# A graph convolution whose 16 edge tiles a turn are split 12 gathered and 4 taken instead of 11 and 5, with attributes and masks in four buffers instead of three

## The chip, the core and the metric

The program runs on one core of a Trainium2 chip. The metric is the device time of the whole program in microseconds (us). Nothing runs on the other cores. The engines are called here as the profile calls them: PE (TensorE: matmuls, with PEld for the loads of its stationary operand), DVE (VectorE), ACT (ScalarE), POOL (GpSimd), and SP (SyncE), which only issues DMAs.

## What is computed

A chain of graph layers over 3125 nodes with 96 features and 53125 edges sorted by destination. The change touches only the second layer, two edge convolutions with a segment maximum:

```python
def _egnn_conv(x, src, dst, edge_attr, W_msg, W_edge, W_root, b):
    msg = x[src] @ W_msg + edge_attr @ W_edge
    agg = jax.ops.segment_max(msg, dst, num_segments=x.shape[0])
    agg = jnp.where(jnp.isneginf(agg), 0.0, agg)
    return agg + x @ W_root + b
...
c1 = jax.nn.leaky_relu(_egnn_conv(X, src, dst, edge_attr, W1_msg, W1_edge, W1_root, b1))
c2 = jax.nn.leaky_relu(_egnn_conv(c1, src, dst, edge_attr, W2_msg, W2_edge, W2_root, b2))
```

Before it stand a normalized adjacency's build and two hops, behind it sixteen hops, then two graph convolutions with a graph norm.

## The kernel before

`edge_conv` is called twice, once for each convolution. The product `x @ W_msg` is already there for every node, in two f16 halves of 96 columns: in HBM as `messages` (`y_d`) and in SBUF as `rows` (`y`). What is left is to fetch, for each edge, the row of its source node, turn it so that features lie on partitions, add the edge's attributes times `W_edge`, and take a running maximum along the edges.

The edges are cut into tiles of 128 (`ET`), 16 tiles make a turn (`IT`), and there are 26 turns (`N_IT`). A turn has four groups of four tiles (`GT`); a group is one PSUM bank and one scan. There are two ways to fetch a tile's 128 rows:

- **Gathered** tiles, the first `FROM_POOL` of a turn: POOL issues one indirect DMA for each tile (the loop that ends at line 1246), which reads the rows of `messages` into `gathered`, a buffer for two turns. A helper, `room`, holds a gather back until the buffer's earlier use is over and until PE has got a certain way into the turn before.
- **Taken** tiles, the rest (`TAKEN`): PE multiplies one-hot matrices with `rows`. The 3125 nodes are 25 blocks of 125, so each taken tile costs 25 matmuls of 192 columns (`take`, line 1276), in 8 chunks of 3 or 4 blocks (`CHUNKS`). The one-hots of a block are made by DVE for all taken tiles at once (`one_hots`, line 1342), from source numbers that SP loads and ACT offsets (line 1395). ACT brings the taken rows from PSUM to `evacuated` (line 1402).

Each engine has its instructions in an order written out by hand and runs them in that order. PE's turn is: messages of a group (the attribute matmul of 512 columns at line 1255, then a wait for the group's rows, then two matmuls for each tile at 1264 and 1265), two chunks of takes for the turn ahead, and the four transposes of a scanned group (line 1303). The wait for gathered rows stands between line 1255 and line 1264, and everything behind it on PE waits too. DVE alternates one scan (line 1352) with two chunks of one-hots. ACT copies transposed groups out (line 1410) and issues their stores. SP loads attributes (line 1201) and masks (line 1203) `AHEAD` groups ahead, in as many buffers.

POOL starts its gathers as soon as the phase begins. PE first has to take the whole of turn 0 (`takes(0, ...)`), so POOL is ahead of it by something over a turn at the start. Behind a convolution all engines meet at a barrier; then POOL fetches one row for each node from the stored running maxima (line 1452).

Of the kernel before, what the change touches and what calls it, by code (L numbers as in the profile page):

```python
# [57 lines left out]
GT = 4  # L58
GW = GT * ET
IT = 16  # L60
N_IT = NE_T // IT
FROM_POOL = 11
CHUNKS = tuple(range(3 * h, 3 * h + 3) for h in range(7)) + (range(21, 25),)
NC = len(CHUNKS)
SLOTS = (0, 3, 6, 9)
RING = 13
ACCS = 4
AHEAD = 3
AE = 4 * 32
HP = 80  # L70
NPREP = 50
# [17 lines left out]
@contextmanager  # L89
def phase_semaphores(nc):  # L90

    made = []

    def sem(name):
        made.append(nc.alloc_semaphore(name=name))
        return made[-1]

    yield sem

    nc.clear_and_free_semaphores(made)  # L100
    nc.all_engine_barrier()


def build(nc, x, src, dst, src_cols, ea_t, w, out):
    top = ExitStack()
    with top:
# [36 lines left out]
        with ExitStack() as s1:  # L143
# [3 lines left out]
            with ExitStack() as st:  # L147
                hs = hop_state(ctx, st, "l0", teleports=False)
                stored = hops(ctx, "l0", hs, xs, 1.0, 0.0, 2, norm=xs, out=xs_d, halves=AttrHalves(ctx, st, "l0a"), later=True)
            node_product(ctx, "c1w", xs, "W1_msg", "W1_root", "b1", y16=y, parked=stored)  # L150
        edge_conv(ctx, "c1", "W1_edge", y, ends=True)
        with ExitStack() as st:
            c1 = st.enter_context(nc.sbuf_tensor("c1", [128, T, F], F32))
            conv = ConvResult(ctx, st, "c1r", c1)
            node_product(ctx, "c2w", c1[0:P, :, :], "W2_msg", "W2_root", "b2", y16=y, conv=conv)
        edge_conv(ctx, "c2", "W2_edge", y)
        xs = keep("x_state_back", [P, T, F], F32)
        with ExitStack() as st:
# [982 lines left out]
def edge_conv(c, tag, w_edge, y, ends=False):  # L1141
# [4 lines left out]
    idx_all = c["idx_all"]  # L1146
    TAKEN = IT - FROM_POOL
    TE = TAKEN * ET
# [2 lines left out]
    LEFT = E - (EP - GW)  # L1151
    LEFT_TAKEN = E - (EP - TE)

    by_dma = [list(range(g * GT, min(g * GT + GT, FROM_POOL))) for g in range(-(-FROM_POOL // GT))]
    from_dma = [min(GT, max(0, FROM_POOL - g * GT)) for g in range(GT)]
    with ExitStack() as st:
        sem = st.enter_context(phase_semaphores(nc))

        def sb(name, shape, dt):
            return st.enter_context(nc.sbuf_tensor(f"{tag}_{name}", shape, dt))  # L1160
        gat = sb("gathered", [ET, 2, FROM_POOL, 2 * F], F16)
        tak = sb("evacuated", [ET, TAKEN, 2 * F], F16)
        scanned = sb("scanned", [F, 2, GW], F32)
        attr = sb("attr", [AE, AHEAD, GW], F16)
        mk = sb("mask", [F, AHEAD, GW], BF16)
        back = sb("back", [ET, 2, GT * F], F32)
# [8 lines left out]
        tr = st.enter_context(nc.psum_tensor(f"{tag}_tr", [128, 2, BANK], F32))  # L1175
        s_w, s_wf, s_we, s_init, s_zero, s_msg, s_scan, s_tr, s_back, s_srcs, s_off, s_hot, s_took, s_pair, s_evac = (
            sem(f"{tag}_{n}") for n in ("w", "wf", "we", "init", "zero", "msg", "scan", "tr", "back", "srcs", "off", "hot", "took", "pair", "evac"))
        s_gat = [[sem(f"{tag}_gat{k}_{g}") for g in range(len(by_dma))] for k in range(2)]
        none = tak[0:1, 0, :].bitcast(F32) if ends else None
        s_none = sem(f"{tag}_none")  # L1180
        s_ea, s_mk = ([sem(f"{tag}_{n}{k}") for k in range(AHEAD)] for n in ("ea", "mk"))
        s_st = [sem(f"{tag}_st{k}") for k in range(2)]
# [4 lines left out]
        with nc.Block() as block:  # L1187
            @block.sync
            def _(sp):
                def load_srcs(i, width):  # L1190
                    sp.wait_ge(s_off, i + 1)
                    at_edge = (i * IT + FROM_POOL) * ET
                    sp.dma_start(srcs[:, 0:width], c["src_d"][:, at_edge:at_edge + width]
                                 .to_broadcast([128, width])).then_inc(s_srcs, 16)

                def load_group(i, g, width):
                    n = i * GT + g
                    k = n % AHEAD
                    sp.wait_ge(s_msg, n + 1 + GT - AHEAD)
                    for q in (0, AE // 2):  # L1200
                        sp.dma_start(attr[q:q + AE // 2, k, 0:width], halves_v[:, n * GW:n * GW + width]).then_inc(s_ea[k], 16)
                    sp.wait_ge(s_scan, n + 1 + GT - AHEAD)
                    sp.dma_start(mk[:, k, 0:width], c["mask_d"][:, n * GW:n * GW + width].to_broadcast([F, width])).then_inc(s_mk[k], 16)
# [14 lines left out]
            @block.gpsimd  # L1218
            def _(pool):
                for s in (s_msg, s_scan, s_tr, s_back):  # L1220
                    pool.sem_inc(s, GT)
                pool.sem_inc(s_off, 1)
                for s in s_st:
                    pool.sem_inc(s, 16)
                pool.iota(lane[:, :], pattern=[[0, 1]], base=0, channel_multiplier=-1,
                          allow_small_or_imprecise_dtypes=True).then_inc(s_init, 1)

                def room(i, j):

                    step, late = divmod(j, 3)  # L1230
                    if late == 0:
                        pool.wait_ge(s_msg, (i + 1) * GT + step + 1)
                    else:
                        pool.wait_ge(s_took, (i + 1) * (NC - 1) + 2 * step + late)

                for i in range(N_IT):
                    for g, tiles in enumerate(by_dma):
                        for j in tiles:
                            if i >= 2:
                                if j % GT == 0:  # L1240
                                    pool.wait_ge(s_msg, (i - 1) * GT + g + 1)
                                room(i - 2, j)
                            pool.indirect_dma_start(  # L1243
                                out=gat[:, i % 2, j, :], out_offset=None, in_=c["y_d"],
                                in_offset=bass.IndirectOffsetOnAxis(ap=idx_all[:, i * IT + j:i * IT + j + 1], axis=0),
                            ).then_inc(s_gat[i % 2][g], 16)

            @block.tensor
            def _(pe):
                def messages(i, g):  # L1250
                    n = i * GT + g
                    k = g % 2
                    pe.wait_ge(s_scan, n + (GT - 1))
                    pe.wait_ge(s_ea[n % AHEAD], 32 * (n // AHEAD) + 32)
                    pe.matmul(msg[0:F, k, :], we[:, :], attr[:, n % AHEAD, :], start=True, stop=False)
                    if from_dma[g]:
                        pe.wait_ge(s_gat[i % 2][g], 16 * from_dma[g] * (i // 2 + 1))
                    if from_dma[g] < GT:
                        pe.wait_ge(s_evac, NB * (i + 1))
                    for j in range(GT):  # L1260
                        t = g * GT + j
                        to = msg[0:F, k, j * ET:(j + 1) * ET]
                        row = gat[:, i % 2, t, :] if t < FROM_POOL else tak[:, t - FROM_POOL, :]
                        pe.matmul(to, row[:, 0:F], ident16[:, :], start=False, stop=False)
                        last = pe.matmul(to, row[:, F:2 * F], ident16[:, :], start=False, stop=(j == GT - 1))  # L1265
                    last.then_inc(s_msg, 1)
# [273 lines left out]
```

## Time and profile before

| | us |
|---|---|
| median of 3 runs | 2127.17 (2126.82 to 2127.77) |
| profiled execution, its time | 2124.36 |
| profiled execution, its span | 2122.5 |
| first gather of convolution 1 / first row fetch behind it | 259.98 / 649.30 |
| first gather of convolution 2 / first row fetch behind it | 696.57 / 1085.46 |

All times inside a run are counted from the start of its span. The two convolutions together last 778 us from the first gather to the first row fetch behind, a little over a third of the span. The profiled execution is 2.8 us below the median of the timed runs.

### The profile page before, as it was taken

The numbers are of one execution on the slowest core, as the hardware profiler recorded it, in microseconds if no ns is written. First come the engines' busy times: TensorE is split into PE (matmuls) and PEld (weight loads), VectorE is DVE, ScalarE is ACT, GpSimd is POOL, SyncE is SP. The second block draws the span as 40 slices with busy tenths as digits, with TensorE's granted clock in tenths as the row PEclk, the third lists the DMA queues.
The fourth block names the chain that finished last, engine by engine and source line by source line (L and its number), as shares of the span: only waits on it lengthen the run. The fifth ranks groups of instructions, "written<-read, shape, count | busy, mean of one in ns | idle before, by whom it ended". The sixth has DMA issues, their size and how long they took to land. (4 is left out here: it accounts for less than half of the span.)

```text
span 2122.5 us, 55791 instructions
## 1 busy us (share of the span) xinstructions
PE 1905.3 (90%) x22813; PEld 1865.4 (88%) x22813; DVE 1274.5 (60%) x3480; ACT 670.2 (32%) x1913; POOL 730.8 (34%) x756
## 2 busy tenths in 40 slices
PE   4579699999994799999936999999999999999968
PEld 3579599999993799999936999999999999999958
DVE  8956488888873688888855444444344444446335
ACT  6833322222222122222212333332323233334134
POOL 2467277777754677777740000000000000000000
PEclk9899899999996899999967999999999999999979
DMA  3034456666653566666640000000000000000001
GB/s 81 1 88 135 115 141 175 169 168 173 176 159 101 129 172 175 169 168 177 170 120 6 2 2 2 2 2 2 2 2 2 2 2 2 2 2 2 1 3 24
DMA packets 150816, 160.33 MB, mean 76 GB/s; under 512 B 43421, under 2 KB 139288, under 8 KB 150561
## 3 DMA queue, kind: packets, MB, share of 16 engines
q1 hardware_dynamic: 98169, 80.74, 14.4%
q0 software_dynamic: 20464, 32.18, 8.3%
q10 hardware_dynamic: 31928, 43.84, 5.7%
q8 instruction: 180, 2.95, 0.6%
q14 instruction: 75, 0.61, 0.1%
HBM read 100.90 MB, written 55.75 MB: 74 GB/s over the span
## 5 line engine op out<-in xcount | busy, mean ns | idle before, releaser
L1243 POOL DMA_INDIRECT c_gathered<-messages,idx_all x572 | 556.1, 972 | 174.8 <-issue 146.5
L1276 PE MATMUL c_taken<-rows,c_hot 125*128 125x192 f16 x6500 | 572.7, 247 | 25.8 <-DVE c_hot L1342 25.8
L1276 PEld LDWEIGHTS c_taken<-rows,c_hot 125*128 125x128 f16 x6500 | 536.9, 98 | 26.8 <-issue 26.4
L820 PE MATMUL l_ps<-rows,counts 125*128 125x192 f16 x5625 | 469.8, 248 | 56.1 <-DVE rows L889 56.1
L820 PEld LDWEIGHTS l_ps<-rows,counts 125*128 125x128 f16 x5625 | 467.8, 98 | 57.0 <-issue 56.4
L820 PE MATMUL l_ps<-l_u,counts 125*128 125x192 f16 x5625 | 465.5, 246 | 0.0
L820 PEld LDWEIGHTS l_ps<-l_u,counts 125*128 125x128 f16 x5625 | 464.2, 98 | 0.0
L1342 DVE TENSOR_SCALAR c_hot<-c_offset_srcs 125x640 f16<-125x640 f16 x1300 | 376.1, 345 | 99.3 <-PE c_taken L1276 88.0
L906 DVE SCALAR_TENSOR_TENSOR l_uf<-l_ps,l_cf,l_wide 125x96 f32<-125x96 f32 x400 | 127.1, 318 | 333.4 <-ACT l_wide L857 333.4
L1352 DVE TENSOR_TENSOR_SCAN c_scanned<-c_mask,c_scanned,c_msg 96x512 f32<-96x512 bf16 x208 | 265.1, 1274 | 35.6 <-PE c_msg L1265 29.1
L857 ACT ACTIVATE l_wide<-l_ps,l_cl 125x96 f32<-125x96 f32 x400 | 136.0, 340 | 311.8 <-PE l_ps L820 306.5
L1410 ACT ACTIVATE c_back<-c_tr 128x384 f32<-128x384 f32 x208 | 102.0, 490 | 400.0 <-PE c_tr L1303 398.2
L820 PE MATMUL g_ps<-rows,counts 125*128 125x192 f16 x1250 | 107.3, 251 | 11.1 <-DVE rows L889 11.1
L820 PEld LDWEIGHTS g_ps<-rows,counts 125*128 125x128 f16 x1250 | 106.4, 100 | 12.0 <-issue 11.5
L913 DVE SCALAR_TENSOR_TENSOR l_u<-l_u,l_uf 125x96 f16<-125x96 f16 x225 | 64.5, 286 | 80.2 <-ACT l_u L863 80.2
L910 DVE TENSOR_TENSOR l_uf<-l_uf,l_wide 125x96 f32<-125x96 f32 x400 | 103.1, 258 | 13.6
L863 ACT ACTIVATE l_u<-l_uf 125x96 f16<-125x96 f32 x225 | 63.6, 283 | 147.5 <-DVE l_uf L910 135.4
L1303 PE MATMUL c_tr<-ident,c_scanned 96*128 96x96 f32 x832 | 103.7, 246 | 4.2 <-DVE c_scanned L1352 4.2
L1402 ACT ACTIVATE c_evacuated<-c_taken 128x384 f16<-128x384 f32 x156 | 62.5, 435 | 114.2 <-PE c_taken L1276 100.2
L863 ACT ACTIVATE rows<-l_uf 125x96 f16<-125x96 f32 x175 | 49.5, 283 | 118.4 <-DVE l_uf L910 118.4
L1303 PEld LDWEIGHTS c_tr<-ident,c_scanned 96*128 96x128 f32 x832 | 81.3, 141 | 5.2 <-ACT c_back L1410 5.2
L458 PE MATMUL count_ps<-b_hot,b_low 125*128 125x125 f16 x625 | 53.1, 238 | 34.3 <-DVE b_hot L567 33.9
(252 smaller groups left out, 1606.0 us busy)
## 6 DMA issues: line engine op xcount, KB each, us to landing
running_max<-c_back ACTq DMA_DIRECT2D x208, 192.0 KB
c_attr<-attr_halves SPq DMA_DIRECT2D x412, 64.0 KB
c_mask<-segment_mask SPq DMA_DIRECT2D x206, 96.0 KB
c_gathered<-messages,idx_all POOLq DMA_INDIRECT x572
c_srcs<-sources SPq DMA_DIRECT2D x50, 160.0 KB
l0a_raw<-in_ea_t SPq DMA_DIRECT2D x50, 132.8 KB
attr_halves<-l0a_hi SPq DMA_DIRECT2D x50, 66.4 KB, 2.0
attr_halves<-l0a_lo SPq DMA_DIRECT2D x50, 66.4 KB, 2.1
```

What stands on the lines that cost most here:

```text
L820: return pe.matmul(ps[:, t % HB, 0:2 * F], at[:, k, t * P:t * P + 128], u[hop % 2][:, k, :], start=(k == 0), stop=(k == T - 1), skip_group ...
L857: act.activation(clo[:, b, :], ps[0:P, b, F:2 * F], ACT.Copy, scale=cl[:, t:t + 1]).then_inc(s_clo, 1)
L863: act.activation(u[(hop + 1) % 2][:, t, 0:F], uf[:, t, :], ACT.Copy, scale=1.0 / LO).then_inc(s_hi, 1)
L906: v.scalar_tensor_tensor(uf[:, t, :], ps[0:P, b, 0:F], cf[:, t:t + 1], clo[:, b, :], ALU.mult, ALU.add).then_inc(s_w, 1)
L910: v.tensor_tensor(uf[:, t, :], uf[:, t, :], xa[:, t, :], ALU.add).then_inc(s_uf, 1)
L913: v.scalar_tensor_tensor(u[(hop + 1) % 2][:, t, F:2 * F], u[(hop + 1) % 2][:, t, 0:F], -LO, uf[:, t, :], ALU.mult, ALU.add).then_inc(s_u, 1)
L1243: pool.indirect_dma_start(out=gat[:, i % 2, j, :], out_offset=None, in_=c["y_d"], in_offset=bass.IndirectOffsetOnAxis(ap=idx_all[:, i * IT ...
L1276: return pe.matmul(acc[:, (NB * i + j // 2) % ACCS, j % 2 * (2 * F):(j % 2 + 1) * (2 * F)], hot[:, slot + k, j * ET:(j + 1) * ET], y[:, t, :],
L1303: last = pe.transpose(tr[0:ET, g % 2, j * F:(j + 1) * F], scanned[0:F, g % 2, j * ET:(j + 1) * ET], ident[0:F, 0:F])
L1342: last = v.tensor_scalar(hot[:, SLOTS[h % len(SLOTS)] + k, :], off[:, :], float(t * P - SRC_MID), None, ALU.is_equal)
L1352: v.tensor_tensor_scan(scanned[0:F, k, :], mk[:, n % AHEAD, :], msg[0:F, k, :], scanned[0:F, 1 - k, GW - 1:GW], ALU.add, ALU.max).then_inc ...
L1410: act.activation(back[:, g % 2, :], tr[0:ET, g % 2, 0:GT * F], ACT.Copy, scale=1.0 / YS).then_inc(s_back, 1)
```

## The change

`FROM_POOL` goes from 11 to 12, so 12 tiles of a turn are gathered and 4 are taken, and groups 0 to 2 are gathered whole while group 3 is taken whole. `AHEAD` goes from 3 to 4, so attributes and masks have four buffers and SP may load each a group earlier. The rest follows: sizes that depend on `TAKEN` shrink by a fifth, the list of tiles for each group becomes a plain range, and `room` asks for nothing where the chunk it would wait for doesn't exist (tile 11).

```diff
-FROM_POOL = 11
+FROM_POOL = 12
...
-AHEAD = 3
+AHEAD = 4
...
-    by_dma = [list(range(g * GT, min(g * GT + GT, FROM_POOL))) for g in range(-(-FROM_POOL // GT))]
-    from_dma = [min(GT, max(0, FROM_POOL - g * GT)) for g in range(GT)]
+    GG = FROM_POOL // GT
...
                     if late == 0:
                         pool.wait_ge(s_msg, (i + 1) * GT + step + 1)
-                    else:
+                    elif 2 * step + late < NC:
                         pool.wait_ge(s_took, (i + 1) * (NC - 1) + 2 * step + late)
...
-                    for g, tiles in enumerate(by_dma):
-                        for j in tiles:
+                    for g in range(GG):
+                        for j in range(g * GT, g * GT + GT):
...
-                    if from_dma[g]:
-                        pe.wait_ge(s_gat[i % 2][g], 16 * from_dma[g] * (i // 2 + 1))
-                    if from_dma[g] < GT:
+                    if g < GG:
+                        pe.wait_ge(s_gat[i % 2][g], 16 * GT * (i // 2 + 1))
+                    else:
                         pe.wait_ge(s_evac, NB * (i + 1))
```

PE, the messages of group 2 of the first turn and the takes behind them, before (a row is line, operation, output, inputs, output shape, and how many stand in a row; `c_` stands for either convolution):

```order
L1255 MATMUL c_msg<-c_attr,c_we 96x512
L1264 MATMUL c_msg<-ident,c_gathered 96x128
L1265 MATMUL c_msg<-ident,c_gathered 96x128
L1264 MATMUL c_msg<-ident,c_gathered 96x128
L1265 MATMUL c_msg<-ident,c_gathered 96x128
L1264 MATMUL c_msg<-ident,c_gathered 96x128
L1265 MATMUL c_msg<-ident,c_gathered 96x128
L1264 MATMUL c_msg<-ident,c_evacuated 96x128
L1265 MATMUL c_msg<-ident,c_evacuated 96x128
L1276 MATMUL c_taken<-rows,c_hot 128x192 x30
L1303 MATMUL c_tr<-ident,c_scanned 128x96 x4
```

and the same place in the changed kernel (its lines are one lower):

```order
L1254 MATMUL c_msg<-c_attr,c_we 96x512
L1263 MATMUL c_msg<-ident,c_gathered 96x128
L1264 MATMUL c_msg<-ident,c_gathered 96x128
L1263 MATMUL c_msg<-ident,c_gathered 96x128
L1264 MATMUL c_msg<-ident,c_gathered 96x128
L1263 MATMUL c_msg<-ident,c_gathered 96x128
L1264 MATMUL c_msg<-ident,c_gathered 96x128
L1263 MATMUL c_msg<-ident,c_gathered 96x128
L1264 MATMUL c_msg<-ident,c_gathered 96x128
L1275 MATMUL c_taken<-rows,c_hot 128x192 x24
L1302 MATMUL c_tr<-ident,c_scanned 128x96 x4
```

The fourth tile of the group comes from the gather, and 24 matmuls of takes stand where 30 did (28 where 35 did in the last two chunks of a turn). Nothing changes its place.

POOL, the whole of a convolution:

```order
-L1218 UNCONDITIONAL_BRANCH
-L1225 IOTA c_lane 125x1
-L1243 DMA c_gathered<-messages,idx_all 128x192 x286
-L1187 UNCONDITIONAL_BRANCH
+L1217 UNCONDITIONAL_BRANCH
+L1224 IOTA c_lane 125x1
+L1242 DMA c_gathered<-messages,idx_all 128x192 x312
+L1186 UNCONDITIONAL_BRANCH
```

POOL issues 312 gathers of 128 rows instead of 286, one behind another, with nothing else between them. On DVE the scans and the count of one-hots stay, and each one-hot has 512 columns instead of 640.

## Rows read from the trace of the kernel before

**Rows 1.** The page: busy time and share of the span, engine by engine.

```profile
PE 1905.3 (90%) x22813; PEld 1865.4 (88%) x22813; DVE 1274.5 (60%) x3480; ACT 670.2 (32%) x1913; POOL 730.8 (34%) x756
```

**Rows 2.** Busy time in a stretch of one turn (us, instructions, clock).

```profile
core 0: us, PE busy (x) PEld busy (x) DVE busy (x) ACT busy (x) POOL busy (x), PEclk, DMA share, GB/s
844.35:858.66 14.31, 14.31 (x180) 13.94 (x179) 12.54 (x29) 3.99 (x9) 10.96 (x12) 1.00 0.61 164
```

**Rows 3.** PE in order of time within that turn: start, duration, instruction.

```profile
844.43 0.38 PE L1255 MATMUL c_msg<-c_attr,c_we 128*96 128x512 f16 x1
845.10 2.64 PE L1276 MATMUL c_taken<-rows,c_hot 125*128 125x192 f16 x30
847.57 0.50 PE L1303 MATMUL c_tr<-ident,c_scanned 96*128 96x96 f32 x4
847.90 0.38 PE L1255 MATMUL c_msg<-c_attr,c_we 128*96 128x512 f16 x1
```

**Rows 4.** Busy time with gathered rows in each convolution: PE, PEld, POOL.

```profile
259.90:624.90 365.00, 41.75 (x536) 39.89 (x536) 277.75 (x286) 0.99 0.63 165
696.50:1062.10 365.60, 41.74 (x536) 39.88 (x536) 278.35 (x286) 0.99 0.64 166
```

**Rows 5.** POOL's waits ahead of gathers, convolution 1: total, times, longest (us).

```profile
POOL c_gathered L1243 <- issue: 75.3, 246, 0.6
POOL c_gathered L1243 <- PE c_taken L1276: 8.8, 29, 0.3
```

**Rows 6.** POOL in order of time: first and last gathers, row fetches behind.

```profile
259.98 1.06 POOL L1243 DMA_INDIRECT c_gathered<-messages,idx_all  x1 [0.58 <-issue]
...
614.90 0.94 POOL L1243 DMA_INDIRECT c_gathered<-messages,idx_all  x1 [0.30 <-issue]
...
623.65 0.94 POOL L1243 DMA_INDIRECT c_gathered<-messages,idx_all  x1 [0.30 <-issue]
649.30 0.94 POOL L1452 DMA_INDIRECT c<-running_max,end_idx  x1 [24.71 <-POOLq L101]
650.54 0.94 POOL L1452 DMA_INDIRECT c<-running_max,end_idx  x1 [0.30 <-issue]
...
696.57 0.95 POOL L1243 DMA_INDIRECT c_gathered<-messages,idx_all  x1 [0.53 <-issue]
...
1060.83 0.94 POOL L1243 DMA_INDIRECT c_gathered<-messages,idx_all  x1 [0.30 <-issue]
1085.46 0.94 POOL L1452 DMA_INDIRECT c<-running_max,end_idx  x1 [23.68 <-PEq L1479]
```

**Rows 7.** DVE: the last two scans of each convolution.

```profile
641.32 1.27 DVE L1352 TENSOR_TENSOR_SCAN c_scanned<-c_mask,c_scanned,c_msg 96x512 f32<-96x512 bf16 x1 [0.20 <-DVE c_scanned L1352]
642.82 1.28 DVE L1352 TENSOR_TENSOR_SCAN c_scanned<-c_mask,c_scanned,c_msg 96x512 f32<-96x512 bf16 x1 [0.22 <-DMA c_mask<-segment_mask]
...
1078.74 1.28 DVE L1352 TENSOR_TENSOR_SCAN c_scanned<-c_mask,c_scanned,c_msg 96x512 f32<-96x512 bf16 x1 [0.20 <-DMA c_mask<-segment_mask]
```

**Rows 8.** The row fetches at line 1452: time from issue to landing.

```profile
DMA to landing us min/median/max: 2.4/2.5/4.5
```

**Rows 9.** POOL and DVE in order of time around one long gather.

```profile
358.95 1.34 POOL L1243 DMA_INDIRECT c_gathered<-messages,idx_all  x1 [0.30 <-issue]
359.40 0.76 DVE L1342 TENSOR_SCALAR c_hot<-c_offset_srcs 125x640 f16<-125x640 f16 x3
```

**Rows 10.** The gathers as one group (ns, min/median/max).

```profile
L1243 POOL DMA_INDIRECT c_gathered<-messages,idx_all x572: 940/944/1522, 260.0 to 1060.8; - x191
```

**Rows 11.** Busy time in two stretches of the build, columns as in rows 2.

```profile
57.30:70.70 13.40, 9.30 (x99) 8.59 (x100) 13.40 (x13) 9.28 (x19) 0.00 (x0) 0.50 0.00 0
83.00:118.00 35.00, 16.73 (x290) 15.04 (x290) 29.49 (x19) 29.80 (x61) 31.22 (x7) 1.00 0.01 2
```

**Rows 12.** PE's waits for attributes, convolution 1: total, times, longest (us).

```profile
PE c_msg L1255 <- DMA c_attr<-attr_halves: 1.8, 3, 1.0
```

**Rows 13.** PE in order of time: its first messages in convolution 1.

```profile
278.62 0.39 PE L1255 MATMUL c_msg<-c_attr,c_we 128*96 128x512 f16 x1 [0.96 <-DMA c_attr<-attr_halves]
```

More of the change, by code:

```diff
@@ L1177, in edge_conv @@
             sem(f"{tag}_{n}") for n in ("w", "wf", "we", "init", "zero", "msg", "scan", "tr", "back", "srcs", "off", "hot", "took", "pair", "evac"))
-        s_gat = [[sem(f"{tag}_gat{k}_{g}") for g in range(len(by_dma))] for k in range(2)]
+        s_gat = [[sem(f"{tag}_gat{k}_{g}") for g in range(GG)] for k in range(2)]
         none = tak[0:1, 0, :].bitcast(F32) if ends else None
```

## The prediction

> **What bounds the kernel now.** I read the busy table first, to see which engine could be the bound at all: PE is busy for 90% of the span, POOL for 34% [rows 1]. These are averages over stages, and the change touches one, so I went on to one turn of a convolution. There PE is busy for 14.31 us of 14.31, at the full granted clock of 2.4 GHz [rows 2]. PE is the bound, and a turn is the sum of its instructions. In order of time, one quarter of it runs from 844.43 to 847.90, 3.47 us: 0.67 us until the takes begin, 30 takes that last 2.47 us to the transposes (0.082 us each), and 0.33 us of transposes. Three such quarters and one with 35 takes (0.41 us more) make 14.3 [rows 3]. So 125 takes are 10.3 us of the 14.31.
>
> Then I asked who is next. POOL's busy share in that turn, 10.96 of 14.31, looks like room to spare, and this is the number that misleads. A gather is 0.94 us long and has 0.30 us ahead of it [rows 6, 10]. The wait table says that such a gap is never over 0.3 us (0.6 for the very first), whether PE or nothing is named as its releaser [rows 5]: POOL was held by nothing. The gap also stands ahead of row fetches that wait for nothing [rows 6]. So I count 0.30 us as part of a gather, and the undisturbed pitch is 1.25 us (614.90 to 623.65 in seven). From first gather to last, plus one pitch, POOL used 364.9 us in convolution 1 and 365.5 in convolution 2 for 286 gathers, 1.277 us each; busy time says the same: 277.75 us over 286 is 0.971, plus 0.30 [rows 4, 6]. Times 11 that is 14.04 us a turn, against PE's 14.31. POOL is nearly full already, 98%.
>
> **The change on PE.** 25 takes less a turn, 25 x 0.082 = 2.06 us, everything else on PE as before: 12.25 us a turn. Were PE to stay the bound this would be worth 26 x 2.06 = 53.6 us in each convolution.
>
> **The change on POOL.** 12 gathers a turn. Without any disturbance 12 x 1.25 = 15.0 us, at the pitch of before 15.3 us. Both are above 12.25 and also above 14.31. PE has its lead to lose first: POOL begins 18.6 us ahead of PE's first messages [rows 6, 13], 1.3 turns, and PE gains 3 us a turn on it, so after four turns or so PE stands at the wait between lines 1254 and 1263 for rows in flight. From there POOL sets the pace, and behind PE's wait stand the takes and transposes, so DVE, ACT and the stores follow at POOL's pace too. The work between the waits fits: PE has about 3 us of idle time a turn, DVE needs at most its 12.5 us [rows 2] of over 15. `room` asks for messages of two turns before and takes that PE did in that turn, all done by then, so POOL runs free from first gather to last.
>
> **The sum.** I count a convolution from POOL's first gather.
>
> Undisturbed, 312 x 1.25 = 390.0 us. The measured excess over 286 x 1.25 = 357.5 us was 7.4 and 8.0 us, 7.7 on average; what is it? The row of a long gather shows it: the gather at 358.95 takes 1.34 instead of 0.94 us and ends at 360.29, while DVE's run of one-hots ends at 360.16 [rows 9]. It looks as if POOL had to wait for DVE's run to be over, and went on 0.13 us later. The excess should then go with DVE's time in one-hots. Their number stays and their columns fall by a fifth; with fixed parts in each I take 0.9 of 7.7, 6.9 us. That makes 396.9 us for the 312.
>
> The Trainium skill has this as a rule (SBUF — State Buffer, "SBUF: two separate sides" and "Who interferes with whom"): a `tensor_scalar` of DVE in a 2-port mode keeps GpSimd out of the shared port for the whole instruction, so it can't write descriptors, and goes on about 115 ns after DVE's end. The trace agrees, with the 0.13 us above. By it alone the excess could fall to nothing if gathers and one-hots came to lie apart, or rise if they fell together.
>
> The end: the last gather starts one pitch before those 396.9 us are over, its rows land 2.5 us after its issue (that of the row fetches, the same kind of DMA [rows 8]), the messages of a group, 0.67 us with the attribute matmul [rows 3], and the hop to DVE take some 0.8 us, and the last scan begins 1.5 us after the one before (641.32 to 642.82) [rows 7]. From the last scan to the first row fetch behind the barrier it was 6.5 us in convolution 1 and 6.7 in 2 [rows 6, 7], which stays. Convolution 1: 259.98 + 395.65 + 2.5 + 0.8 + 1.5 + 6.5 = 666.9, against 649.30: +17.6. Convolution 2, with the start at 696.57: 1103.7 against 1085.46: +18.3. Together **+35.9 us**.
>
> **The four buffers** are worth nothing here. All that PE ever waited for attributes in convolution 1 was 1.8 us in 3 places [rows 12], mostly at its very start, and now PE's start is covered by the 1.3 turns that POOL needs anyway. If that cover were gone, it could give back those 1.8 us each time. Smaller source loads, offsets (ACT) and two evacuations instead of three lie beside other work already and stay there. A twelfth gather a turn adds 9% to what gathers move, less source data goes the other way; no wait on landed rows shows before, and only the last landing counts: between 2.4 and 4.5 us [rows 8], so 0 to +2 us each.
>
> On the profiled execution, 2124.4 + 35.9 = 2160.3 us. The median of the runs shown is 2.8 us higher, so I forecast **2163 us**.
>
> **Rivals.**
>
> *The collisions fall in step.* With POOL the bound, DVE's runs are released by landed gathers, so a turn looks like the one before, and a collision, once there, comes back every turn. Before, POOL and PE drifted and the excess averaged out. In step it may be nothing at all: -6.9 us each, 2149 us. Or each turn holds one of the longest kind, 1.522 against 0.944 us [rows 10]: 26 x 0.58 = 15.1 instead of 6.9, +8.2 each, 2179 us. I see nothing that tells which, and split evenly: 0.15 and 0.15.
>
> *The clock falls as well.* PE will stand idle in pieces of up to some 2 us. In the build it was busy for 16.73 us of 35 at full clock; but in another stretch, busy for 9.30 of 13.40 us, the clock was 0.50 (1.2 GHz) throughout [rows 11]. So it may fall in places. At half the clock PE's turn would be near twice 12.25 us; but then it is busy all the time, as in the turns at full clock, and its 3 us of slack a turn takes up some 6 us at half clock. Only if each turn had 10 us of it would it cost, 2 us a turn: 26 x 2 x 2 = 104 us, some 2265 us. Chance 0.04.
>
> *It gets faster, because a gather's price is not fixed.* PE's 12.25 us would then count: if POOL could issue 12 in that, at 1.02 us, both convolutions would shorten by nearly 53.6 us, to 2020 us. The point from which it decides is worked out from the same chain: to end where it ended, 311 pitches must fit into 649.30 - 259.98 - 11.3 = 378.0 us, 1.215 us each. For it speaks only that 0.30 us of each pitch is not work that the profile shows. Against it, 572 gathers with none under 0.940 us [rows 10], and the same 0.94 and 0.30 us in the row fetches, where DVE rests [rows 6]. Chance 0.03. The Trainium skill would speak for it (DMA: Bandwidth & Descriptors, "Anatomy of one DMA — SWDGE (gpsimd) path"): it gives about 50 ns of dispatch and a "small, variable" cost to descriptor generation, with most of the 2 us in the write receipt, which POOL doesn't wait for. By that POOL would have much room; this trace disagrees with its 0.94 us on POOL for each.
>
> *No difference*: a pitch by chance near 1.215, 0.02.
>
> **How the numbers follow.** My own case has 0.61, between 2156 and 2170 us. With the two cases in step the range is 2148 to 2180 us, and holds a little over 0.8, as some of each lies outside. A measurement of this kernel can tell about 0.2% (4 us) from no change; all cases but the last two lie above that: slower 0.95, same 0.02, faster 0.03.
>
> **What would show it.** PE's waits list "c_msg <- DMA c_gathered" with some 3 us a turn, 60 to 70 us in each convolution, where nothing stood. POOL: 312 gathers, gaps of 0.30 throughout, a pitch of 1.25 to 1.29, and turns of 15.0 to 15.5 us on every engine. The first row fetches stand at about 667 and, shifted by the first convolution's 18 us, 1121. Hops behind are unchanged. PE's busy time is 2 x 26 x 2.06 = 107 us lower in sum of pitches, to no use. Wrong would make me: a pitch below 1.22; waits of PE on DVE or on evacuated rows instead of gathers; or a granted clock of 0.5 over long parts of the convolutions.

## The result, and the profile after

The changed kernel takes 2176.61 us (median of 8 executions, 2173.42 to 2179.86), the kernel before on the same chip 2127.02 us (8, 2125.26 to 2128.94). The ratio is 1.0233, 95% interval 1.0221 to 1.0244: 49.6 us slower. The forecast was 35.9 us slower, 2163 us; 2176.6 lies inside its range (2148 to 2180), 13.6 us above the forecast.

First the page of the changed kernel: busy time of each engine, the granted clock in 40 slices, and POOL's gathers.

```profile
PE 1849.3 (85%) x21513; PEld 1786.9 (82%) x21513; DVE 1217.2 (56%) x3480; ACT 648.8 (30%) x1861; POOL 788.2 (36%) x808
...
PEclk9999799999996899999985999999999999999969
...
L1242 POOL DMA_INDIRECT c_gathered<-messages,idx_all x624 | 613.4, 983 | 190.7 <-issue 167.5
```

PE does 56 us less than in [rows 1], and the kernel is slower. No engine is at more than 85%, and POOL, which sets the pace, stands at 36%. So I looked at a turn, as before the change: here is one of 15.25 us in the first convolution.

```profile
core 0: us, PE busy (x) PEld busy (x) DVE busy (x) ACT busy (x) POOL busy (x), PEclk, DMA share, GB/s
445.30:460.55 15.25, 13.29 (x154) 12.43 (x153) 11.23 (x32) 3.56 (x7) 11.59 (x13) 0.94 0.59 160
```

PE was busy for all of its 14.31 us in [rows 2]; now it is idle for 2 us of 15.25, and where it is busy, it is so partly at the lower of its two clock levels (0.94 on the mean of the stretch). POOL is busy for 11.59 us, and with 0.30 us ahead of each of its 12 gathers that is the whole turn. The view of waits says what PE stands at (in all, times, longest, in us; whole run):

```profile
PE c_msg L1263 <- DMA c_gathered<-messages,idx_all: 100.3, 62, 3.7
...
PE c_msg L1254 <- DMA c_attr<-attr_halves: 13.1, 10, 2.1
```

and the same view for POOL, ahead of its gathers in convolution 1:

```profile
POOL c_gathered L1242 <- issue: 82.9, 271, 0.6
...
POOL c_gathered L1242 <- PE c_taken L1275: 7.3, 24, 0.3
...
POOL c_gathered L1242 <- PE c_msg L1264: 5.2, 17, 0.3
```

The first list has a row that did not exist; the second has no gap above those of [rows 5]: POOL is held by nothing, and PE mainly by POOL. In order of time, POOL's first and last gathers and the row fetch behind them (these answer to [rows 6]):

```profile
259.43 1.06 POOL L1242 DMA_INDIRECT c_gathered<-messages,idx_all  x1 [0.57 <-issue]
...
660.11 0.94 POOL L1242 DMA_INDIRECT c_gathered<-messages,idx_all  x1 [0.30 <-issue]
672.35 0.94 POOL L1451 DMA_INDIRECT c<-running_max,end_idx  x1 [11.30 <-POOLq L101]
...
721.44 0.95 POOL L1242 DMA_INDIRECT c_gathered<-messages,idx_all  x1 [0.55 <-issue]
...
1121.89 0.94 POOL L1242 DMA_INDIRECT c_gathered<-messages,idx_all  x1 [0.30 <-issue]
1133.71 0.94 POOL L1451 DMA_INDIRECT c<-running_max,end_idx  x1 [10.87 <-PEq L1478]
```

From the first gather to the row fetch it is 412.92 us in convolution 1 and 412.27 in convolution 2, against 389.32 and 388.89 [rows 6]: +23.6 and +23.4, 47.0 of the 52.9 us by which the span grew (2175.4 against 2122.5). The idle time ahead of the row fetch was 24.71 us and is 11.30: POOL used to finish long before PE, and now PE has only the last group left when POOL is done. The other 5.9 us lie outside: 1.8 between the convolutions (672.35 to 721.44, against 649.30 to 696.57), 4.7 behind the second row fetch, -0.6 ahead of the first gather. The profiled execution of before was 2.7 us under its median, so of this remainder only some 3 us are to be explained; I have no cause for them. Much of the 5.9 us may be scatter between executions. Behind the second row fetch the same code took 1036.3 to 1040.0 us in the twelve kernels below, 1037.1 before and 1041.7 in the changed one; between the convolutions it took 48.3 to 49.8 us in all twelve, and the 47.3 of before is the odd one.

### The profile page after: what moved, and what is told of

The parts are those of the page before. It is cut to its first block and busy times, and to the rows that moved or that the text cites. A ratio compares the mean times of both kernels' runs of the same rounds, so it can differ in the third digit from the quotient of the medians.

```text
span 2175.4 us, 53139 instructions
## 1 busy us (share of the span) xinstructions
PE 1849.3 (85%) x21513; PEld 1786.9 (82%) x21513; DVE 1217.2 (56%) x3480; ACT 648.8 (30%) x1861; POOL 788.2 (36%) x808
## 3 DMA queue, kind: packets, MB, share of 16 engines
q1 hardware_dynamic: 98169, 79.04, 13.6%
## 5 line engine op out<-in xcount | busy, mean ns | idle before, releaser
L1242 POOL DMA_INDIRECT c_gathered<-messages,idx_all x624 | 613.4, 983 | 190.7 <-issue 167.5
L1275 PE MATMUL c_taken<-rows,c_hot 125*128 125x192 f16 x5200 | 489.3, 254 | 24.6 <-DVE c_hot L1341 24.6
L1275 PEld LDWEIGHTS c_taken<-rows,c_hot 125*128 125x128 f16 x5200 | 449.8, 101 | 27.9 <-issue 25.2
L1341 DVE TENSOR_SCALAR c_hot<-c_offset_srcs 125x512 f16<-125x512 f16 x1300 | 319.2, 303 | 53.4 <-PE c_taken L1275 39.2
L1263 PE MATMUL c_msg<-ident,c_gathered 128*96 128x128 f16 x624 | 91.9, 228 | 100.4 <-DMA c_gathered<-messages,idx_all 100.3
L1263 PEld LDWEIGHTS c_msg<-ident,c_gathered 128*96 128x96 f16 x624 | 73.9, 127 | 124.8 <-DMA c_gathered<-messages,idx_all 124.3
L820 PEld LDWEIGHTS g_ps<-rows,counts 125*128 125x128 f16 x1250 | 107.2, 101 | 12.1 <-issue 11.5
L910 DVE TENSOR_TENSOR l_uf<-l_uf,l_wide 125x96 f32<-125x96 f32 x400 | 103.3, 258 | 13.6
L1302 PE MATMUL c_tr<-ident,c_scanned 96*128 96x96 f32 x832 | 108.6, 255 | 1.9 <-DVE c_scanned L1351 1.9
L1254 PE MATMUL c_msg<-c_attr,c_we 128*96 128x512 f16 x208 | 81.3, 391 | 13.2 <-DMA c_attr<-attr_halves 13.1
L1264 PE MATMUL c_msg<-ident,c_gathered 128*96 128x128 f16 x624 | 89.3, 224 | 0.0
```

The source lines that it names most:

```text
L820: return pe.matmul(ps[:, t % HB, 0:2 * F], at[:, k, t * P:t * P + 128], u[hop % 2][:, k, :], start=(k == 0), stop=(k == T - 1), skip_group ...
L910: v.tensor_tensor(uf[:, t, :], uf[:, t, :], xa[:, t, :], ALU.add).then_inc(s_uf, 1)
L1242: pool.indirect_dma_start(out=gat[:, i % 2, j, :], out_offset=None, in_=c["y_d"], in_offset=bass.IndirectOffsetOnAxis(ap=idx_all[:, i * IT ...
L1275: return pe.matmul(acc[:, (NB * i + j // 2) % ACCS, j % 2 * (2 * F):(j % 2 + 1) * (2 * F)], hot[:, slot + k, j * ET:(j + 1) * ET], y[:, t, :],
L1302: last = pe.transpose(tr[0:ET, g % 2, j * F:(j + 1) * F], scanned[0:F, g % 2, j * ET:(j + 1) * ET], ident[0:F, 0:F])
L1341: last = v.tensor_scalar(hot[:, SLOTS[h % len(SLOTS)] + k, :], off[:, :], float(t * P - SRC_MID), None, ALU.is_equal)
```

## The experiments

In all of them "excess" is what the gathers of a convolution last over 0.944 us each, summed. The gap of 0.305 us between them was the same in every kernel (one gap of 1.75 us in one kernel aside), so the first gather to the last plus a pitch is their number x 1.249 us plus the excess. "Small" are hits of 0.02 to 0.15 us on one gather, "large" those above. Both are read from one profiled execution of each kernel, and counted by me from its gathers. In six of the kernels (three buffers, narrow one-hots, twelfth gather left out, PE filled, four and eight turns) the undisturbed gather is itself 2 to 3 ns longer, which alone puts some 0.7 us a convolution into the excess. Ratios are to the kernel before, run on the same chip; differences in us to the changed kernel are between chips on which the kernel before has 2127.0 to 2128.0 us. The edits are cut down to the lines that matter.

### Is it the four buffers?

```
-AHEAD = 4
+AHEAD = 3
```

> The changed kernel (12 gathered, 4 taken) with attributes and masks in three buffers again. Theory (POOL's 312 gathers set the pace, the buffers are worth nothing): 2177 us, within 3 of the changed kernel, pitch of a gather 1.288 us as there. Rival (a part of the loss comes from the fourth buffer, whose earlier loads meet the gathers in the DMA queues): some 10 us faster than the changed kernel, 2167 us, with a shorter excess over 1.25 us a gather.

Measured: 2175.94 us, ratio 1.0233 (1.0213 to 1.0253). No difference from 2176.61, within some 4 us. The four buffers are worth nothing, and the slowdown belongs to the 12 and 4 tiles. The excess is 14.5 and 11.8 us here, 12.3 and 12.1 in the changed kernel: a scatter of some 2 us, to be kept in mind below. The converse, four buffers in the kernel before, wasn't tried.

### Is it the number of gathers?

```
-for j in range(g * GT, g * GT + GT):
+for j in range(g * GT, g * GT + GT - (i >= 2 and g == GG - 1)):
```

> The changed kernel, but from turn 2 on the gather of a turn's twelfth tile is left out, and PE uses the rows that turns 0 and 1 left there (so the messages of that tile are not those of the reference). PE's, DVE's and ACT's work is that of the changed kernel. Theory (POOL is the bound at 1.288 us a gather): 24 x 1.288 = 31 us less in each convolution, 2177 - 62 = 2115 us. Rival (PE's waits come from the landing of rows or from work queued behind the waits, not from the number of gathers): less than 20 us in all, above 2157 us.

Measured: 2119.36 us, ratio 0.9966 (0.9954 to 0.9977), 57.3 us under the changed kernel. 48 gathers x 1.25 = 60 us less, and the excess is 14.5 and 14.2 us a convolution, which takes 4 back. So the time follows the number of gathers, with no other engine's work changed, and PE still waits 62.2 us for gathered rows (both convolutions; 100.3 in the changed kernel). This holds the main step of the prediction: POOL's issue is the bound.

### Is the price of a gather fixed, or does it go by its rows?

```
-out=gat[:, i % 2, j, :]
+out=gat[0:(ET if i < 2 else ET // 2), i % 2, j, :]
```

> The changed kernel with gathers of 64 rows instead of 128 from turn 2 on (the other rows stay as turns 0 and 1 left them, so the messages are not the reference's). What is a gather's 0.94 us made of? If it goes by rows, a gather takes about 0.5 us, the pitch is 0.8 us, POOL needs 9.6 us a turn and PE is the bound at 12.25 us: some 2020 us. If it is fixed, nothing changes: 2177 us.

Measured: 2148.51 us in its one execution, 28.1 us under the changed kernel and far from 2020. The gathers of convolution 1 as one group (ns, min/median/max; its first two turns still with 128 rows):

```profile
L1242 POOL DMA_INDIRECT c_gathered<-messages,idx_all x312: 893/903/1429, 258.9 to 646.9; - x156
```

They last 903 ns with 64 rows, and 945 with 128 (the row of the changed kernel stands further down). Half of the rows save 0.04 us of 1.25; if cost is linear in rows, 0.86 us of the 0.94, and 0.30 us of gap, are paid per instruction. So it is the number of gathers that counts, hardly what they carry, and the transfers behind them aren't the limit, as half of the bytes gives hardly more back than this. Of the 28.1 us, 2 x 24 x 12 x 0.042 = 24.2 are this saving.

### Where does the excess come from?

The excess was my term of 6.9 us a convolution. In the changed kernel it is 12.3 and 12.1 us, where the kernel before has 7.8 and 8.4. Two kernels ask whether it goes with DVE's one-hots, one by their length, one by their form. The first:

```
+cols = TE if i == 0 else 32
-hot[:, slot + k, :],      off[:, :]
+hot[:, slot + k, 0:cols], off[:, 0:cols]
```

> The changed kernel, but behind turn 0 each one-hot instruction of DVE writes 32 of its 512 columns only; the rest of the one-hots stays what turn 0 made it, so the taken rows are not those of the reference. Count and order of instructions are the same on every engine. Theory (the 12 us in each convolution over 312 x 1.25 us are collisions of gathers with DVE's one-hots): the excess falls from 12.2 to under 2 us a convolution, the whole to about 2177 - 21 = 2156 us. Rival (the excess has another cause, such as more rows in flight or the DMA rings): it stays at 12 us, 2177 us.

Measured: 2154.01 us, ratio 1.0129 (1.011 to 1.0148). The excess is 1.4 and 1.1 us: 22 us less of it, 22.6 us less time. These are the rows of DVE's one-hots in 350 us of convolution 1 (ns, min/median/max), in the kernel before, in the changed one, and in this one:

```profile
L1342 DVE TENSOR_SCALAR c_hot<-c_offset_srcs x578: 292/326/579, 299.7 to 630.7; 125x640 f16<-125x640 f16 x193
```

```profile
L1341 DVE TENSOR_SCALAR c_hot<-c_offset_srcs x568: 261/283/534, 299.8 to 646.8; 125x512 f16<-125x512 f16 x190
```

```profile
L1342 DVE TENSOR_SCALAR c_hot<-c_offset_srcs x569: 144/167/409, 300.2 to 635.2; 125x32 f16<-125x32 f16 x190
```

The change took a fifth of the columns but only 13% of the duration (326 to 283 ns). Were the excess to go by that duration, it would have fallen; it rose. The second kernel keeps the duration and changes where the operand comes from: 128 columns of f32 out of PSUM in place of 512 of f16 out of SBUF.

```
-v.tensor_scalar(hot[:, slot + k, :],    off[:, :],            ...)
+v.tensor_scalar(hot[:, slot + k, 0:ET], still[0:P, 0:ET],     ...)   # still: a zeroed bank of PSUM
```

> The changed kernel, but behind turn 0 each one-hot instruction of DVE reads 128 still columns of f32 from a PSUM bank of their own and writes the first 128 columns of its one-hot (so the taken rows are not the reference's); the taken rows have three PSUM banks instead of four for that, which changes no wait. DVE is kept about as long as before for each (a pass over 128 f32 from PSUM instead of 512 f16 from SBUF), in the same places, but with one SBUF operand only. Theory (a gather waits while DVE has both its ways into SBUF, in the fast form of an f16 SBUF to SBUF instruction): the excess over 1.25 us a gather falls from 12 to under 2 us in each convolution, as with narrow one-hots, 2155 us. Rival (any long run of DVE's writes holds a gather up): it stays near 12, 2175 us.

Measured: 2152.27 us, ratio 1.0112 (1.0096 to 1.0127), excess 0.2 and 0.3 us. For the bank, the sums of the takes have three banks instead of four. The row of the gathers in convolution 1, in the changed kernel, in this one, and this one's row of one-hots:

```profile
L1242 POOL DMA_INDIRECT c_gathered<-messages,idx_all x312: 940/945/1827, 259.4 to 660.1; - x156
```

```profile
L1243 POOL DMA_INDIRECT c_gathered<-messages,idx_all x312: 940/944/1063, 258.9 to 647.5; - x156
```

```profile
L1345 DVE TENSOR_SCALAR c_hot<-c_still x569: 258/280/293, 299.9 to 634.0; 125x128 f16<-125x128 f32 x190
```

DVE is as busy as before in one-hots (median 280 ns each, against 283), and the longest gather is 1063 ns instead of 1827.

Have gathers and one-hots only moved apart in time? No: in both convolutions together the gathers lie beside one-hots for 273 us in this kernel and for 291 in the changed one. Of the 438 gathers of the changed kernel that meet a one-hot, 221 are hit (0.02 us or more); here 408 meet one out of PSUM, and none is hit. The few hits left in this kernel stand beside the full one-hots of turn 0, except that of the very first gather. So POOL is not held because DVE is busy, but because DVE is busy with this form of instruction: f16 in and out, both in SBUF. The Trainium skill says so (SBUF — State Buffer, "Who interferes with whom"): a `tensor_scalar` in a 2-port mode takes the port pair that it shares with GpSimd for the whole instruction. The trace agrees, with 12 us of excess in that form and 0.3 in the other, but not every meeting is a hit: 217 of the 438 gathers aren't delayed.

One rival is left: the one-hots of the changed kernel also write four times as many columns as these, and 128 columns from SBUF to SBUF weren't run. But of the 340 gathers that meet one-hots of 32 columns in the kernel above 5 are still hit, so fewer columns alone are a poor account of the 0 in 408.

### Why did the excess rise: hits in step, or a slower PE?

Counting hits of each size in the trace: small ones went from 31 and 31 a convolution (3.2 us each) to 94 and 108 (7.0 and 7.9 us), large ones from 14 and 13 (4.4 and 5.1 us) to 10 and 10 (5.2 and 4.2 us). The whole rise is in the small ones. The longest are the kind that I knew. POOL and DVE in order of time at one of them:

```profile
471.98 1.63 POOL L1242 DMA_INDIRECT c_gathered<-messages,idx_all  x1 [0.30 <-issue]
```

```profile
471.42 1.37 DVE L1341 TENSOR_SCALAR c_hot<-c_offset_srcs 125x512 f16<-125x512 f16 x6
```

DVE's six one-hots end at 472.79 and the gather, which began at 471.98, at 473.61, 0.69 us late. It ends 0.82 us behind DVE, not 0.13 as in [rows 9]. It looks as if POOL goes on when DVE's run is over, and as if what is then left of the gather depended on where it was caught; two gathers can't show more.

Most turns of the changed kernel have no such hit: they have some four small ones, 0.25 to 0.30 us in sum, and last about 15.25 us turn after turn; one turn in three has a large one as well and lasts 15.5 to 16.3. The small ones are partly in step: a turn's fourth gather is hit in 33 of the 52 turns and its ninth in 29, its eleventh in 9, where in the kernel before no place has more than 10.

But being in step isn't what makes them many. I sorted the gathers of several kernels by the one-hots that they meet:

| kernel, one-hots | met | hit | mean of small hits over all met, ns |
|---|---|---|---|
| before, 640 columns | 525 | 88 (17%) | 12 |
| eight turns (below), 640 | 491 | 124 (25%) | 10 |
| three turns (below), 640 | 455 | 80 (18%) | 11 |
| three turns, 512 | 57 | 27 (47%) | 34 |
| two turns (below), 640 | 490 | 78 (16%) | 9 |
| two turns, 512 | 39 | 16 (41%) | 27 |
| changed, 512 | 438 | 221 (50%) | 34 |
| PE filled (next), 512 | 531 | 177 (33%) | 29 |

In the kernels with three and two turns PE is the bound and both widths stand side by side; the small hits go with the one-hots of 512 columns there as well, three times as much as with those of 640. In the kernel with eight turns PE waits for POOL in 30 places and all one-hots are wide; its small hits are as few as before. So, as far as these counts go, the rise goes with the one-hots of 512 columns and not with POOL as the bound. Why these hit more often than those of 640, when those of 32 hardly hit at all, isn't shown.

PE also ran at the lower clock in pieces, 34.1 us between 268 and 660 and 27.3 between 735 and 1120, and may so have released DVE in another rhythm. Two kernels fill PE's idle time. One has 25 takes more in each turn:

```
-for j in range(TAKEN):
+for j in (0, 1, 1, 2, 3):
```

> The changed kernel, but PE adds the rows of the second taken tile twice, one more matmul for each of the 25 blocks (so the rows of that tile are doubled): PE is given back the 2.06 us a turn that the change took from it. Theory (PE's time is idle time now): 2177 us, within 4, and PE's waits for gathered rows fall by some 50 us in each convolution. Should the clock have fallen for PE's idle pieces at a cost, it is some 3 to 6 us faster, 2172 us. Rival (PE's takes still count, partly): 20 us or more slower, above 2197 us.

Measured: 2166.19 us, ratio 1.0182 (1.0162 to 1.0201): PE does 2 x 26 x 2.06 us more work, and the kernel is 10.4 us faster than without it. My theory said 2177. PE waits 32.8 us for gathered rows where it waited 100.3. The windows of the changed kernel and of this one over 350 us of convolution 1 (columns as above):

```profile
300.00:650.00 350.00, 298.64 (x3449) 280.14 (x3447) 248.93 (x659) 80.82 (x159) 266.92 (x273) 0.96 0.61 160
```

```profile
300.00:650.00 350.00, 337.66 (x4130) 324.12 (x4128) 261.93 (x671) 82.68 (x163) 266.11 (x276) 1.00 0.63 163
```

With PE's idle time filled its clock is 1.00 here, and POOL issues 276 gathers in this stretch instead of 273. The longest gather of convolution 1 is 1177 ns where it was 1827; large hits are 1 and 3 in place of 10 and 10, small ones 89 and 86, the excess 8.4 and 9.2 us. In sum the large hits fell from 9.4 to 1.4 us, and the small ones stayed (14.9 and 15.3): what the filling removes are the large ones.

The other fills PE ahead of a group's messages only (turns 1 to 24), and leaves the takes and so DVE's releases as the change has them:

```
+for _ in range(9):
+    pe.matmul(acc[...4 * F:BANK], y[:, 1, 0:ET], y[:, 0, 0:BANK - 4 * F], start=False, stop=False)
 pe.wait_ge(s_scan, n + (GT - 1))
```

> The changed kernel with 9 idle matmuls of 128 columns ahead of each group's messages (turns 1 to 24), written where nothing reads, the result unchanged: about 2 us of PE's idle time a turn is filled as when one tile was taken twice, which gave 2166 us, but the takes themselves stay short, so DVE's one-hots are released at the changed kernel's pace. If the clock at its upper level is what gave the 10 us, this gives them as well: 2166 us, with under 10 us at the lower clock and few gathers over 1.1 us. If it was the longer takes that spread DVE's one-hots, the clock stays up but the long gathers stay too: 2172 us or more.

Measured: 2170.42 us, ratio 1.0196 (1.018 to 1.0211), between the two answers: 6.2 of the 10.4 us, though its interval overlaps that of the filled kernel. Large hits are 7 and 11, the excess 10.4 and 9.2 us. It doesn't settle whether the clock or the pace of DVE's releases weighs more; both may have a part. What it can't tell is whether the clock costs time by itself. For that I filled PE's turns in the kernel with narrow one-hots, where hardly a collision is left to remove:

> The changed kernel with both edits at once: one-hots of 32 columns behind turn 0 (as in the kernel with narrow one-hots, 2154 us) and 25 takes more a turn that fill the idle time of PE (as in the filled kernel, 2166 us against 2177). The narrow one-hots leave part of the comparison out, and the extra takes add rows that don't belong into the sums. The question is what the filling is worth where collisions are gone already. Theory A, PE's lower clock and DVE's later release only cost time by the collisions that they bring about: then hardly anything is left to give back but the ends of the convolutions, 2151 to 2154 us, and the excess over 1.25 us a gather stays at 1 to 2 us a convolution. Theory B, the lower clock costs time of its own beside the collisions (as its share was near 65 us in the narrow kernel too): then the 10 us come back here as well, about 2144 us.

Measured: 2149.06 us, ratio 1.0101 (1.0084 to 1.0118), 5.0 us under the narrow kernel's 2154.01, nearer to theory A but past its range (on two chips, on which the kernel before has 2127.17 and 2127.88). From first gather to row fetch the profiles give 401.97 and 401.22 us without and 400.80 and 401.02 with the filling, 1.4 us less in sum, while the excess fell by 1.7; beside the collisions, then, nothing is given back within the convolutions. The same stretches went from 825.2 to 818.5 us with the filling in the changed kernel, 6.7 us. So as far as these profiles tell, PE's idle pieces and its lower clock cost time in the convolutions by the collisions that they lead to, and not beside them. The other 3.6 us of the difference in medians don't stand in the two profiled executions, whose spans are 2150.8 and 2150.5 us; they stay open.

### What would a smaller dose do?

The kernel before, with a twelfth gather (into the first taken tile) in some turns only, which spares PE 25 takes there, 25 x 0.082 = 2.06 us:

```
+TWELVE = (5, 10, 15, 20)
+if i in TWELVE: pool.indirect_dma_start(out=tak[:, 0, :], ...)
-for j in range(TAKEN):
+for j in range(int(i in TWELVE), TAKEN):
```

> The kernel before (11 gathered, 5 taken), but in turns 5, 10, 15 and 20 the twelfth tile is gathered too, straight into its place among the evacuated rows (there is no room in SBUF for another buffer), and PE leaves out its 25 takes. Theory (PE is the bound at 11, POOL's last gather has some 13 us to spare in each convolution, and a gather more costs POOL 1.28 us where it saves PE 2.06 us): PE 4 x 2.06 = 8.2 us less in each convolution, POOL's end still in time, 2127 - 16 = 2111 us. Rival (at 11 the kernel waits for POOL already, or the twelfth gather's wait holds up those behind it): no change or slower, 2127 us or more.

Measured: 2120.6 us, ratio 0.9966 (0.9954 to 0.9979), faster than before by 7.2 us, where I had said 16. With turns 3, 6, ..., 24, eight of them:

> The same with eight such turns (3, 6, 9, ... 24). Theory (the two lines cross near four turns): PE alone would give 16.5 us in each convolution, but POOL ends 8 x 1.28 = 10.2 us later, of which it had 13 less the 16.5 that PE gains: POOL's end decides, 3 to 5 us less than the kernel before in each convolution, 2119 us, slower than with four turns. Rival (POOL's price for a gather is hidden or smaller than 1.28): 2127 - 33 = 2094 us.

Measured: 2138.05 us, ratio 1.0047 (1.0033 to 1.006): slower, with PE waiting 34.5 us for gathered rows, which is 5.8 us in the kernel with four. The turn from gain to loss comes between four and eight turns, where I had expected a gain with eight too, because the excess rose here to 15.2 and 14.3 us (four turns) and 17.7 and 18.8 us (eight), most of it large hits (28, 24 and 34, 38). These profiled executions were the slowest of their kernels, 5.6 and 5.0 us above the medians, so in the others the excess was probably smaller. Why the large hits rose isn't shown.

Fewer turns, and one-hots without the column range of the gathered tile in those turns, three of them (6, 13, 20) and two (8, 17):

```
+c0 = ET if i in TWELVE else 0
-hot[:, slot + k, :],     off[:, :]
+hot[:, slot + k, c0:TE], off[:, c0:TE]
```

> As the version with four turns of 12 gathers in the kernel before (2120.6 us), but three turns (6, 13 and 20), and DVE makes no one-hots for the tile that is gathered there. PE saves 6.2 us in each convolution instead of 8.2; the 2.5 to 3 us that it waited for the last gathers should be gone, and DVE's shorter one-hots should bring the next source numbers earlier and so the attributes, whose waits were 8.6 us in all. 2127.8 - 12.4 + 2 = 2117 us. If the growth of the excess (from 8 to 15 us in each convolution) is what took the rest of the gain, it is no better than 2120 us.

> The same with two turns (8 and 17): PE saves 4.1 us in each convolution, nothing waits for gathers: 2127.8 - 8.2 + 1 = 2120 us. Were PE's savings never to reach the end, 2127 us.

Measured: 2116.43 us with three turns, ratio 0.9947 (0.9934 to 0.9961), the fastest kernel of all here, 11.6 us under the one before on the same chip (2128.0) and 60 under the changed one; 2123.45 us with two, 0.998 (0.997 to 0.999). PE's waits in the two convolutions of the kernel with three turns:

```profile
PE c_taken L1285 <- DVE c_hot L1352: 24.8, 2, 13.1
PE c_tr L1312 <- DVE c_scanned L1362: 4.3, 8, 1.1
PE c_msg L1262 <- DMA c_attr<-attr_halves: 4.3, 7, 1.1
```

There is no wait for gathered rows (the 24.8 us are PE's two starts): PE is the bound, its work is 2 x 3 x 2.06 = 12.4 us less, and nearly all of that arrives. This kernel differs from the one with four turns in two things, the turns and the narrower one-hots, and no run separates them. With two turns it is 8.2 us less, and 4.6 arrive, 3.5 us short of what I said; I have no cause for that. In the kernel before, POOL is done with its gathers 25 us ahead of the row fetch, and a tail of 11 to 12 us is needed behind the last one: the difference is 13 us. A tile that changes hands puts POOL's end back by 1.25 us and brings PE's forward by 2.06, 3.3 together, so there is room for about four if the excess stays as it was: three fit, four begin to wait, and with eight POOL's end decides.

## Why the prediction was right, and what was off

- **POOL becomes the bound: right.** Row and wait are those that I named: 312 gathers with gaps of 0.30 us, and PE's wait for gathered rows (I said 60 to 70 us a convolution, they are 49.3 and 50.9). Turns last 15.2 to 16.3 us, where I had 15.0 to 15.5. PE stood at that wait for the first time at 304.15 us, two turns behind its first messages at 276.47, not four. The fall of PE's busy time was to be 107 us and is 56: 1300 matmuls less, but over the two convolutions 77 us more of its busy time lie at the lower clock, which at half speed accounts for at most 38 us; the rest is open. Taking away the twelfth gather gives back 57 us.
- **A fixed price of a gather, against the rival "gets faster": right.** The price went neither down with POOL under pressure (0.940 us at least) nor much with half of the rows.
- **Undisturbed 312 x 1.25 = 390.0: right.** The kernel with one-hots out of PSUM shows it bare, 389.9 us in both convolutions.
- **The excess, "I take 0.9 of 7.7, 6.9 us": the term that was mis-sized.** It measured 12.3 and 12.1 us, which with the rounding of the pitch is 5.0 and 4.8 us too little in the sum for each convolution, 9.8 of the 16.9 us by which the profiled execution missed mine (2177.2 against 2160.3). I scaled a sum of hits by the length of DVE's instructions. The lengths fell by 13%, and the hits rose from 45 and 44 to 104 and 118, all of the rise in small ones: of the gathers that meet a one-hot of 512 columns a third to a half are hit, of those that meet one of 640 a sixth to a quarter, whether POOL or PE is the bound. Why is open.
- **The rival "in step" was half right.** It had hits that come back at the same places, and +8.2 us each at its dear end; but what recurs each turn is not nothing and not one of the longest kind, it is some four small hits, about 0.27 us a turn, 7 us a convolution, and large ones come in one turn of three on top. The measured excess lies between the rival's end and my own case. That comes partly by luck: the rise goes with the one-hots of 512 columns, of which the rival said nothing.
- **The clock: "So it may fall in places" was right and had no price in the sum.** It fell for 61 us in pieces. It costs as a disturbance: filling PE's idle time gave 10.4 us back by medians, 6.7 us in the convolutions by the profiles, all of it excess (24.4 us with both convolutions together, 17.7 filled), and of the excess the large hits. So as far as these profiles tell it isn't a term beside the excess but part of it: of the 10.6 us that the excess had over my 13.8, some 7 go with PE's idle turns, and some 4 are there without them, with the scatter of 2 us in both.
- **The end chain: near.** From the last gather to the row fetch I had 11.3 and 11.5 us, it is 12.24 and 11.82. In convolution 1 the last groups stand at the lower clock; the row fetches came at 672.35 and 1133.71, where I said 667 and 1121; in the second both convolutions' misses and 1.8 us between them stand together.
- **The four buffers worth nothing: right**, by the kernel with three.
- **Not in the sum at all:** 5.9 us outside the convolutions by the profiles, 3 by the medians.

The misses add up: 9.8 of excess, 0.9 and 0.3 of the tails, 5.9 outside, 16.9 us. My own case ended at 2170 us, so 2176.6 lies inside the stated range, 3.4 us from its end, only by the room made for the rival in step.

## What to carry to other kernels

When work is moved from the busiest engine to another, count the receiver in instructions times its undisturbed pitch (duration plus the gap that stands ahead of each), not in busy time: POOL at 34% of the span and 77% of a turn was 98% full. Move only as much as the receiver's lead can take, in some turns and not in all: three turns of 26 gave 11.6 us where all 26 cost 49.6. And don't scale a sum of collisions by the length of what disturbs: here one-hots of 512 columns hit more often than those of 640, and those of 32 hardly at all. Count how many meetings are hits, for each form of the disturbing instruction.

## What I had not expected of the hardware

- An indirect gather by POOL costs almost the same for 64 rows (0.903 us) as for 128 (0.945), with 0.305 us ahead of each in every kernel.
- More work on PE made the kernel faster: 25 idle takes a turn, 2177 to 2166 us. In the changed kernel, where PE stood idle in pieces of some 1 to 3.7 us, it was at the lower clock level for 61 us of the two stretches given above, in the filled one for 7.
- DVE's instruction of the same length disturbs POOL or doesn't by its form: 221 of 438 gathers hit beside 512 columns of f16 from SBUF, none of 408 beside 128 columns of f32 from PSUM. In the disturbing form, 32 columns hit 5 of 340.
- One-hots of 512 columns hit more often than those of 640: 33 to 50% of the gathers that meet one in the kernels of the table, against 16 to 25%. Why is open.
